# A two-layer attention/MLP sandwich on one core: where the second block opens, and constant products in TensorE's waits

## The diff under test

Five edits. (1) In the last round of the attention VectorE makes the low part of the second block's first tile ahead of batch 2's norm, and not behind it. (2) TensorE's q product of that tile waits for the first unit of the last pair's exponentials, its v product for the second, its first transposes for the third; before, the q product waited for all three and for the logarithm of batch 2's deviation. (3) ScalarE evicts the last heads' sums (`last_batch(0)`) behind the norms of heads and the eviction of v, and not ahead of them. (4) `keep_busy`, products of constants whose results nobody reads, is at hand from the start: 8 ahead of the very first q product, 4 ahead of the second block's first, 8 ahead of that tile's transposes, and 14 for 10 in the first handover. (5) In the rounds 4 to 6 of the attention two such products stand ahead of three of the five `s_unit`, and from round 5 on with a wait for the exponentials of the pair before.

```diff
--- before.py
+++ after.py
@@ -579,14 +579,23 @@
         def _(pe):
             mm, tr = nc.tensor.matmul, nc.tensor.transpose
 
+            def keep_busy(count, bank=0):
+
+                bits = C[:, 0:256].bitcast(BF)
+                for _ in range(count):
+                    mm(PS[:, bank, :], bits[:, 0:128], bits, start=True, stop=True)
+
             def q_product(t):
                 (L, b, j), n = t, num(t)
+                if isinstance(b, int) and n == 0:
+                    keep_busy(8)
+                if isinstance(b, int) and n == 32:
+
+                    pe.wait_ge(m_exp, 3 * (PAIRS - 1) + 1)
+                    keep_busy(4)
                 pe.wait_ge(h_ready, n + 1)
                 if isinstance(b, int) and n in (0, 16):
                     pe.wait_ge(w_split, n // 16 + 1)
-                if isinstance(b, int) and n == 32:
-
-                    pe.wait_ge(m_exp, 3 * PAIRS)
                 if isinstance(b, int) and n == 0:
                     pe.wait_ge(vecs_done, 1)
                 if not (isinstance(b, int) and n == 0):
@@ -606,6 +615,8 @@
             def kv_products(t):
                 L, b, j = t
                 split_product(qk_ps[:, 512:1024], L, j, 1).then_inc(qk_done, 1)
+                if isinstance(b, int) and num(t) == 32:
+                    pe.wait_ge(m_exp, 3 * (PAIRS - 1) + 2)
                 split_product(v_ps, L, j, 2).then_inc(qkv_done, 1)
 
             def qk_transposes(t):
@@ -772,6 +783,9 @@
                     last_heads(j)
                 if mlp_due:
                     mlp_variance(t4)
+                if opens(L, b) and j == 1:
+                    pe.wait_ge(m_exp, 3 * PAIRS)
+                    keep_busy(8, 3)
                 if t1 is not None:
                     qk_transposes(t1)
                 if opens(L, b):
@@ -975,10 +989,6 @@
                 for u in units:
                     s_unit(u // 5, u % 5)
 
-            def keep_busy(count):
-
-                for _ in range(count):
-                    mm(PS[:, 0, :], identb, cb[:, 1:5, :].rearrange("p i n -> p (i n)"), start=True, stop=True)
 
             def handover():
 
@@ -1001,7 +1011,7 @@
                 project(t4)
                 p_transposes(t3, t2, None)
                 pe.wait_ge(m_f, 1)
-                keep_busy(10)
+                keep_busy(14)
                 pv(t3)
 
                 _, t1, t2, t3, t4 = stages(1, BATCH, 2, False)
@@ -1036,9 +1046,8 @@
             def layers(block_no):
                 for L in (2 * block_no, 2 * block_no + 1):
                     for j in range(4):
-                        base = block_no * SECOND_NORM
-                        if L % 2 == 0 and j == 0:
-                            pe.wait_ge(lnr_done, base + 3)
+                        if L == 0 and j == 0:
+                            pe.wait_ge(lnr_done, 3)
                         step(L, 0, j)
                         if L == 0 and j == 0:
                             weights()
@@ -1129,6 +1138,11 @@
                     if kind == "scores" and r < PAIRS and 5 * r + i >= AHEAD:
                         if r < LAG:
                             keep_busy(2)
+                        if LAG <= r < LAG + 3 and i in (1, 2, 3):
+                            unit = 2 if i == 3 else 1
+                            if r > LAG:
+                                pe.wait_ge(m_exp, 3 * (r - LAG - 1) + unit + 1)
+                            keep_busy(2, 2 * unit)
                         s_unit(r, i)
                     if kind == "scores" and i == 0 and PAIRS <= r < PAIRS + 3:
                         early_centre(r - PAIRS)
@@ -1277,7 +1291,7 @@
                     mlp_squares(t4)
                 if t0 is not None:
                     squares(t0)
-                if opens(L, b):
+                if opens(L, b) and j:
                     last_batch(j)
                 if mlp_due:
                     q = norm_index(t4[0], t4[1])
@@ -1295,6 +1309,8 @@
                     norms_of_heads(t0)
                 if t0 is not None:
                     v_evict(t0)
+                if opens(L, b) and j == 0:
+                    last_batch(j)
                 if opens(L, b) and j == 2:
                     attention_deviation()
                 if mlp_due:
@@ -1683,7 +1699,7 @@
             def step(L, b, j, live=True):
                 t0, t1, t2, t3, t4 = stages(L, b, j, live)
                 mlp_due = t4 is not None and j == 3
-                if t0 is not None and j == 0:
+                if t0 is not None and j == 0 and not opens(L, b):
                     low_part(t0)
                 first_step = L == 0 and isinstance(b, int) and b == 0 and j == 0
                 if first_step:
@@ -1973,6 +1989,8 @@
                         max_unit(r, i)
                     if kind == "scores" and i == 0 and PAIRS <= r < PAIRS + 3:
                         early_copy(r - PAIRS)
+                    if kind == "scores" and i == 4 and r == PAIRS + 3:
+                        low_part((2, 0, 0))
                     if kind == "scores" and i == 4 and PAIRS < r <= PAIRS + 3:
                         block_norm(SECOND_NORM + r - PAIRS - 1, r - PAIRS - 1)
                     if kind == "slot" and work[i] is not None:
```

## What the kernel has to compute

```python
x = x + 0.5 * ffn(layernorm(x))       # first block, layers 0 and 1
x = x + attn(layernorm(x))            # 16 heads of 8 features, causal, 512 x 512 scores a head
x = x + 0.5 * ffn(layernorm(x))       # second block, the same weights, layers 2 and 3 of the program

# ffn, twice (one pass per layer); shift_token moves features 64:128 one token on
h = shift_token(x)
q, k, v = split(h @ wqkv)             # 8 heads of 64
q, k = l2norm(q) * qs, l2norm(k) * ksc; q, k = rotary_xpos(q, k)
o = local_attention(q, k, v)          # windows of 64, each looks at itself and the one before
x = x + o @ wo
h = layernorm(shift_token(x)) * lg + lb
a, g = split(h @ w1 + b1)
x = x + (a * gelu(g)) @ w2 + b2
```

## The kernel as it stood

| | |
|---|---|
| median of 3 runs | 1039.09 us (1038.07 to 1043.6) |
| the profiled execution | 1043.39 us; its span in the trace 1041.6 us |
| TensorE (PE) busy | 940.4 us, 90% |
| VectorE (DVE) busy | 788.2 us, 76% |
| ScalarE (ACT) busy | 689.1 us, 66% |
| GpSimd (POOL) busy | 501.7 us, 48% |
| TensorE's mean granted clock | 0.973 of full |

### Its profile

One profiled execution on the slowest core, in us unless ns is written; L12 is line 12 of the kernel. 1 busy time (PEld: TensorE's weight loads), 2 busy tenths in 40 slices (PEclk: granted clock), 3 DMA queues, 4 the chain that ended last, 5 costly groups with the idle time before them and its releaser, 6 DMA issues. The chain is left out here.

```text
span 1041.6 us, 23565 instructions
## 1 busy us (share of the span) xinstructions
PE 940.4 (90%) x8231; PEld 639.9 (61%) x8231; DVE 788.2 (76%) x1364; ACT 689.1 (66%) x1848; POOL 501.7 (48%) x503
## 2 busy tenths in 40 slices
PE   6699999999999999898998986799999999999986
PEld 3576767676776756444444533576767667676754
DVE  4787878787787975676786855797878879787864
ACT  3478677777767774345654564687777777777864
POOL 5585547475655633133332234564646556373610
PEclk8799999999999999989998998899999999999999
DMA  7101001010100003030303000010101000010011
GB/s 223 33 22 32 20 20 30 15 28 22 32 20 20 20 21 100 3 90 5 93 3 93 3 2 11 21 26 16 30 20 28 23 23 22 21 30 20 20 31 32
DMA packets 30204, 34.47 MB, mean 33 GB/s; under 512 B 5511, under 2 KB 21175, under 8 KB 30135
## 3 DMA queue, kind: packets, MB, share of 16 engines
q1 hardware_dynamic: 28663, 33.04, 12.2%
q10 hardware_dynamic: 1152, 0.52, 0.2%
q0 software_dynamic: 320, 0.01, 0.0%
HBM read 6.10 MB, written 1.05 MB: 7 GB/s over the span
## 5 line engine op out<-in xcount | busy, mean ns | idle before, releaser
L1212 ACT ACTIVATE arena<-PS,arena 128x128 f32<-128x128 f32 x512 | 182.0, 375 | 111.7 <-DVE arena L1579 111.6
L2009 POOL TENSOR_TENSOR arena<-arena,sinT 128x512 f32<-128x512 f32 x128 | 191.3, 1516 | 112.2 <-DVE arena L1534 112.0
L2028 POOL TENSOR_TENSOR arena<-arena 128x1024 f32<-128x1024 f32 x64 | 121.9, 1905 | 87.7 <-DVE arena L1587 87.7
L646 PE MATMUL PS<-arena 128*64 128x128 f32 x1024 | 126.8, 277 | 22.2 <-ACT arena L1193 20.9
L646 PEld LDWEIGHTS PS<-arena 128*64 128x64 f32 x1024 | 111.3, 138 | 53.3 <-ACT arena L1193 44.9
L2022 POOL TENSOR_TENSOR arena<-arena 128x256 f32<-128x256 f32 x64 | 71.8, 1122 | 129.8 <-DVE arena L1548 125.7
L648 PE MATMUL PS<-arena 128*64 128x128 f32 x1024 | 126.8, 277 | 0.0
L1579 DVE TENSOR_REDUCE arena<-PS 128x4 f32<-128x512 f32 x128 | 87.9, 687 | 32.1 <-PE PS L648 31.3
L648 PEld LDWEIGHTS PS<-arena 128*64 128x64 f32 x1024 | 111.3, 138 | 0.0
L1212 ACT ACTIVATION_READ_ACCUMULATOR arena<-PS,arena 128x1 f32 x512 | 109.1, 213 | 0.0
L602 PE MATMUL PS<-wqkv_s,h_in 128*128 128x512 f32 x192 | 92.1, 480 | 8.9 <-DVE h_in L1516 7.9
(11 more groups left out here) (207 smaller groups left out, 2142.9 us busy)
## 6 DMA issues: line engine op xcount, KB each, us to landing
arena<-arena SPq DMA_DIRECT2D x128, 128.0 KB, 2.3
arena<-nsq SPq DMA_DIRECT2D x72, 128.0 KB
arena<-in_L_ffn_wqkv_dram SPq DMA_DIRECT2D x2, 768.0 KB, 7.2
arena<-constants_dram SPq DMA_DIRECT2D x1, 768.0 KB, 7.3
arena<-arena SPq DMA_DIRECT2D x48, 4.0 KB, 1.8
out_dram<-arena SPq DMA_DIRECT2D x3, 256.0 KB, 2.3
w_s<-in_L_ffn_w_dram SPq DMA_DIRECT2D x1, 682.0 KB, 7.8
arena<-in_L_attn_x_dram ACTq DMA_DIRECT2D x8, 64.0 KB, 3.6
```

Of the source, the lines that this page charges most:

```text
L646: mm(o[0:64].rearrange("p (a c) -> p a c", a=2), qz[:, h, 0:64], split, start=False, stop=h % 4 == 3)
L1212: last = A(p_s[:, k, h, :], sc_ps[:, h * 128:(h + 1) * 128], ACT.Exp, bias=nmax[:, k, h:h + 1], accum_out=den[:, k, h:h + 1])
L2009: last = P.tensor_tensor(rs[:, 512 * c:512 * c + 512].rearrange("p (h a d) -> p h a d", h=HEADS, a=2), swapped, sinT[:, L % 2, j, c, :].re ...
L2028: P.tensor_tensor(p_s[:, k, :, :], p_s[:, k, :, :], rden[:, k, :].rearrange("p (h o) -> p h o", o=1).broadcast_to((128, HEADS, 128)), ALU. ...
```

## Forecast, written ahead of the run

At the second block's opening a chain of small steps, not an engine's throughput, was taken to bind. 3.0 + 0.9 + 2.3 + 0.2 - 0.1 = 6.3 us, from 1039.1 to 1032.8 us, range 1027.5 to 1038.5.

## Timing with the edit

The edit saved 0.55% of the run time.

Over 20 runs of each, the kernel before took 1042.06 us (median; 1037.78 to 1047.03) and the changed one 1035.22 us (1031.66 to 1043.39). The ratio is 0.9945, with a 95% interval from 0.9929 to 0.9961: 5.7 us off 1042.06, between 4.1 and 7.4. That pair is not typical, and the sum further down says where it differs.

A forecast was written before the change was run, and what follows sets the result against it.

The forecast's parts named there:

- The opening: Where the second block opens: earlier low part saves about 3.0 us, full clock in a wait 0.9 us.
- the attention: Rounds 4 to 6, half clock from 453 to 464 us: eighteen constant products remove it, 2.3 us gained.
- The new order: Second block's first tile: low part near 629.5, squares from 632.4 not 636.50; about 3.0 of 4 us reach the next transposes.
- The eight products ahead of the transposes: Second block's first tile: constant products lying in a wait save the half clock of 648 to 652, 0.9 us.
- The start: Kernel start: only 0.2 us gained, since VectorE's tables keep it until the low part at 25.49, whatever TensorE's clock.
- The first handover: From first block to attention: four extra constant products cost 0.1 us.
- The other side: Rounds 4 to 6: clock falls anyway, eighteen products cost 7.7 us, opening gains 3 us, total 1043.8 us; slower had chance 0.08.

## Afterwards

### Why the prediction was right, and which of its terms were not

The forecast was 1032.8 us from a base of 1039.1, a gain of 6.3 us; measured were 5.7 us, between 4.1 and 7.4 (ratio 0.9945, 0.9929 to 0.9961; medians 1042.06 and 1035.22 us). The main cause of the measured outcome is the opening of the second block. It is measured from the start of the last long exponential (ScalarE's last exponential of 1024 columns in the attention) to the squares with which ScalarE begins the norms of heads of a tile. The squares of the fourth tile come after 34.93 us, 40.33 before, and those of the fifth after 45.08, 50.83 before: 5.40 and 5.75 us. The 305.9 us behind them are unchanged. In the traces it takes two things together. With the new order alone the stretch to the fifth tile took 48.61 us and the kernel's ratio was 0.9993 (0.9973 to 1.0012); with all constant products and the old order 48.1 us and 0.9988 (0.9973 to 1.0004); with both at the opening and nothing changed elsewhere 45.11 us and 0.9963 (0.9946 to 0.9979), which is 3.9 us, between 2.2 and 5.6.

By the traces the total came out better than its parts. The opening was forecast at 3.0 + 0.9 = 3.9 us and gave 5.4 to 5.75; the attention was forecast at 2.3 and kept 0.3 to 1.4. Errors of 1 to 2 us with opposite signs cancel in the sum, and so far its closeness is luck. The timed runs are too coarse to say more: with the changes at the opening alone the kernel gained 3.9 us (2.2 to 5.6), which fits the forecast's part for the opening as well as that of the traces. What was right is the place, the chain at the opening, and its first 3 us.

**The new order: 3.0 us forecast up to the first tile's transposes, 3.35 measured.** The chain was read rightly. TensorE's first q product had waited for a low part (the tile's input less its rounded high part) that VectorE made at 633.42, behind a norm, though the high part had been there since 629.45. With the low part first, the squares come 4.2 us earlier. The value products of the last heads can't start ahead of GpSimd's last causal selection, which ends 4.8 us after that exponential's start in both kernels. Before, TensorE's late q, k and v products kept them 3.2 us longer; now they follow it by 0.1 us. So they come 3.1 us earlier, as forecast. GpSimd's clearing follows them (3.2 us). Its sine part of the rotation starts only 2.35 us earlier, since GpSimd's next high part took 1.14 us for 0.29, but then runs 1.0 us shorter (2.50 us for 3.49), because VectorE's cosine product no longer runs beside it. The forecast of 3.0 had this right in sum, not in its parts. What it took for granted is that the value products keep their 2.4 us: with the order alone TensorE idles 2.4 us ahead of them and they took 3.99 us, so that only 2.0 of the 3.35 us reached the transposes.

**The eight products ahead of the transposes: 0.9 us forecast, 2.05 measured at the fourth tile, 2.4 at the fifth.** This is a term that was too small. From the first tile's transposes to the fourth tile's squares it takes 22.04 us before (40.33 less 18.29) and 19.99 after. I had counted only the eight transposes (1.89 us to 1.09). The tail's projection behind them was at half clock as well (1.92 us, then 1.02), and a part of the masks; all stand in TensorE's order ahead of the next scores, which so come 1.24 us earlier behind the transposes. The other 0.8 us are not TensorE's. In the second tile VectorE's cosine product ran into GpSimd's sine product and took 2.07 us, and after the change 1.26, with the sine product held up in its place:

```profile
652.14 2.52 POOL L2009 TENSOR_TENSOR arena<-arena,sinT 128x512 f32<-128x512 f32 x2 [3.97 <-DVE arena L1534]
653.67 2.07 DVE L1548 TENSOR_TENSOR arena<-arena,cosT 128x1024 f32<-128x1024 f32 x1
```

before, and after

```profile
649.34 3.50 POOL L2027 TENSOR_TENSOR arena<-arena,sinT 128x512 f32<-128x512 f32 x2 [3.17 <-DVE arena L1550]
650.43 1.26 DVE L1564 TENSOR_TENSOR arena<-arena,cosT 128x1024 f32<-128x1024 f32 x1
```

The exponentials behind that cosine product wait 1.08 us before and 0.27 after, and the third tile's squares follow them. With the order and only the four products ahead of the first q product the cosine product took 2.22 us, the transposes 1.94, and the fourth tile's squares came after 37.04 us; with only the eight after 34.92, as with all twelve (34.93). That is 2.1 us for the eight. The last 0.35 us of the 2.4 come from a second stretch at half clock between the fourth and the fifth tile, which moves from trace to trace (10.50 us between the two marks before, 10.15 after, 9.09 with only the four, where it is absent). So of the 5.75 us 3.35 lie ahead of the transposes (2.0 with the order alone, the rest only where the value products run at full clock) and 2.05 follow from transposes at full clock.

The Trainium skill, page "TensorE: Matmul & The Clock Gate", section "HAM oscillation — how this bites in real kernels", says that idle waits between bursts of products send the array back to half rate and that the next burst pays for it. These traces agree: the transposes took 1.94 us behind waits of 3.56 and 3.57 us and 1.89 behind 2.71, 1.09 with products in the wait, and 1.06 in a kernel without products in which the wait was only 1.21 us.

**The attention: 2.3 us forecast, most of it given back.** This is the step that failed, by the traces. The half clock between 453 and 464 us did go, and the fifth pair of heads starts its exponentials 23.42 us after the first pair's, not 25.50: 2.1 us, close to the forecast. But most of it was given back one pair later. There TensorE runs the 32 value products and the clock was at half in 476 to 480 us (0.66 of full over that stretch; they took 3.42 us, 2.36 before); the sixth pair starts 32.16 us after the first and not 32.62, 0.46 us earlier. Of the kernels without the 18 products three more had 32.50 to 32.64 us and two, in which the half clock began before 452 us, 33.6 us. So 0.3 to 1.4 us are left at the sixth pair, depending on which trace one compares with. The sum took a half clock saved in one place for a gain that lasts; most of it moved. The timed runs don't settle the rest: the kernels with the opening's products and without the 18 had ratios of 0.9959 to 0.9963, the whole change 0.9945, and the intervals overlap.

**The start: 0.2 us forecast, 0.15 seen.** VectorE, busy with tables, makes the second low part at 25.94 us (25.49 before), whatever TensorE's clock. From there to the second tile's squares it takes 10.59 us in both traces with the eight products ahead of the first q product and 10.73 to 10.74 in the six without. This term was right, and it drowns in the 2 to 3 us by which the start differs from trace to trace.

**The first handover: 0.1 us cost forecast, not settled.** From the last squares of the first block to the first exponential it takes 76.7 and 76.8 us in the two traces with 14 products, 76.3 in two with 10 (one of them that of before) and 75.6 in the other four. The difference is nearly all one wait: the first scores wait for a DMA that copies rows, 1.00 and 1.07 us in the two with 14, 0.53 and 0.56 in the two at 76.3, and not at all in the other four. Whether the four products make that copy late was not tried by itself; at most 1.25 us are lost there.

**The other side.** It was to be 1043.8 us, if the clock fell in rounds 4 to 6 all the same and each of the eighteen products cost 0.43 us. It did not fall there: the granted clock was 1.00 in every stretch of 4 us from 448 to 472 us.

**What the range had to cover.** The same kernel ran between 1037.57 and 1045.02 us on one chip. The base of 1039.1 was the median of three runs; that of twenty was 1042.06, so the forecast gain is better judged by the ratio than by the time. Such differences are seen in the traces as half clock that falls in other places: at the very end three of the eight traces take 56.9 us and five 55.2 to 55.5. The same page of the Trainium skill, section "What's actually happening", says of the start of a kernel that the number of products at half rate differs from run to run. The traces show the like further in: 32 value products took 2.36 us in one kernel and 3.99 in another with the same program up to there and the same idle time ahead of them to 0.07 us.

**What stays open.** One result does not fit the account that both halves are needed. The kernel with the order but without the late eviction and without new products had a ratio of 0.9946 (0.9926 to 0.9966, 7 runs), against 0.9993 (0.9973 to 1.0012, 12 runs) with the late eviction; that is as good as the whole change, though by the medians (1037.01 over 1040.8) it is 0.9964. The traces give 0.5 us in favour of the late eviction at the transposes, and 1.2 us against it at the fifth tile by where the half clock fell. Nothing shows that the late eviction helps. It may well do harm that one trace cannot show, and it was not tried together with the products.

### What to carry to other kernels

A chain at a hand-over between stages is shortened step by step only as far as the last engine that stands in it; forecast it from the end (here GpSimd's clearing behind the last value products), and check what TensorE does in the wait that the earlier start leaves, since the products behind it may then run at half clock and eat the gain. Products of constants pay where they fill a real wait right ahead of work on the critical path (eight of them, 1.7 to 1.9 us long, gave 2.1 where the half clock would otherwise have come); in a stretch where TensorE is busy eighteen of them mostly moved the half clock on (2.1 us gained, 1.6 given back a pair later). When the effect is half a per cent and the runs of one kernel spread over 0.7%, compare stretches between two fixed instructions in the traces, take the mark ahead of the next place where the clock may fall, and let the timed runs confirm the sum.

### What the runs showed of the hardware that was not expected

**VectorE and GpSimd hold each other up.** In the kernel before, VectorE's cosine product and GpSimd's sine product start together and both are long:

```profile
642.75 3.49 POOL L2009 TENSOR_TENSOR arena<-arena,sinT 128x512 f32<-128x512 f32 x2
642.77 2.35 DVE L1548 TENSOR_TENSOR arena<-arena,cosT 128x1024 f32<-128x1024 f32 x1
```

In the changed kernel the cosine product comes first, beside a memset and a cast of GpSimd:

```profile
640.16 0.53 POOL L2093 MEMSET arena<- 128x512 f32 x1
...
640.40 1.22 DVE L1564 TENSOR_TENSOR arena<-arena,cosT 128x1024 f32<-128x1024 f32 x1
...
640.63 1.14 POOL L2013 CAST h_in<-yT 128x128 fp32r<-128x128 f32 x1
```

It takes 1.22 us, the memset is not slowed (0.53 us as before), and the cast, which reads, takes 1.14 us for 0.29 elsewhere: it ends 0.15 us after VectorE's product. The Trainium skill, page "SBUF — State Buffer", section "Who interferes with whom", says that a VectorE instruction with two inputs in SBUF contends with a GpSimd instruction that reads SBUF and not with one that only writes; these rows agree. The order of the two was worth about 1 us of the sine product here. In the next tile it is the other way round: VectorE's product takes 2.07 us and GpSimd's 2.52 before, 1.26 and 3.50 after, and there the shorter cosine product is what brings the third tile's squares forward by 0.8 us. GpSimd's sine product is two instructions of 1.27 us each when nothing is in their way, and taken one by one they show what happens. In the kernel before the first runs from 642.75 to 644.04, VectorE's product ends at 645.12, 1.08 us later, and the second, started at 644.00, ends at 646.24, 1.12 us later again: each ends about its own length after the one that started ahead of it. So in these traces the one that started second waited for the whole of the other, the order of the starts decided which of them paid, and whether that lay in the way of anything had to be read tile by tile.

**Nearly the same wait, another clock.** Ahead of the last value products TensorE idled 2.32 us in one kernel and 2.39 and 2.42 us in two others, with the same products of TensorE's list ahead of it; the value products took 2.36 us in the first, 3.99 and 4.05 us in the others. So one trace at a hand-over like this is one draw, and a gain or loss of 1.6 us in it must be seen in more than one kernel before it is believed.
